# Modulated attention on eight cores: batch 0's keys chunk by chunk, with fewer warm-up products and a reordered opening

## The edit

TensorE makes 3 warm-up products in place of 9 behind the first half of the styles. `first_keys` takes one chunk at a time: chunk 0 for all four head groups, then chunk 1 for one group after the other with the small products between them, then chunks 2 and 3. `style_o` is made in two halves, the first ahead of the last group's chunks 2 and 3, and its wait asks for three head groups that ScalarE has taken out instead of four. ScalarE and VectorE take out the first two head groups before they split batch 1's input, and VectorE forms `demod_ko` earlier.

```diff
--- before.py
+++ after.py
@@ -348,15 +348,17 @@
                                                 cond[:, k, 0:B], start=(k == 0), stop=(k == SC - 1))
                 last.then_inc(s["style_k_ps"], 1)
 
-            def style_o(bank):
-
-                pe.wait_ge(s["kt_act"], C)
-                pe.wait_ge(s["aff_o_loaded"], DMA)
-                for c in range(C):
+            def style_o(bank, half):
+
+                if half == 0:
+                    pe.wait_ge(s["kt_act"], C - 1)
+                    pe.wait_ge(s["aff_o_loaded"], DMA)
+                for c in range(2 * half, 2 * half + 2):
                     for k in range(SC):
                         last = nc.tensor.matmul(bank[:, B * c:B * c + B], aff_o[:, k, P * c:P * c + P],
                                                 cond[:, k, 0:B], start=(k == 0), stop=(k == SC - 1))
-                last.then_inc(s["style_o_ps"], 1)
+                if half == 1:
+                    last.then_inc(s["style_o_ps"], 1)
 
             def partial_rows(bank, chunks, columns, rows):
 
@@ -394,19 +396,21 @@
                 else:
                     pe.wait_ge(s["o_out"], o - FIRST_O + 1)
 
-            def first_keys(p, half):
-
-                bank = bank_of(p) if half == 0 else late_bank(p)
+            def first_keys(p, i):
+
+                bank = bank_of(p) if i < 2 else late_bank(p)
+                if p == 0:
+                    pe.wait_ge(s["wk_act"], i + 1)
+                    pe.wait_ge(x0_loaded[i], DMA)
                 for hh in range(HC):
-                    for i in range(2 * half, 2 * half + 2):
-                        if p == 0 and hh == 0:
-                            pe.wait_ge(s["wk_act"], i + 1)
-                            pe.wait_ge(x0_loaded[i], DMA)
-                        for g in range(G):
-                            last = nc.tensor.matmul(bank[32 * g:32 * g + 32, P * hh:P * hh + P],
-                                                    wk_of[:, i, P * p + D * hh:P * p + D * hh + D],
-                                                    xs[:, 0, i, P * g:P * g + P], start=(i % 2 == 0), stop=(i % 2 == 1))
-                last.then_inc(s["half_ps" if half == 0 else "proj_ps"], 1)
+                    for g in range(G):
+                        last = nc.tensor.matmul(bank[32 * g:32 * g + 32, P * hh:P * hh + P],
+                                                wk_of[:, i, P * p + D * hh:P * p + D * hh + D],
+                                                xs[:, 0, i, P * g:P * g + P], start=(i % 2 == 0 and hh == 0), stop=(i % 2 == 1 and hh == HC - 1))
+                if i == 1:
+                    last.then_inc(s["half_ps"], 1)
+                elif i == C - 1:
+                    last.then_inc(s["proj_ps"], 1)
 
             def projection(p):
                 kind, b, c, half = ITEMS[p]
@@ -483,23 +487,27 @@
 
             warm_up(ps_s[:, 1, :], 4)
             style_k(ps_v[:, 0, :], 0)
-            warm_up(ps_s[:, 1, :], 9)
-            first_keys(0, 0)
+            warm_up(ps_s[:, 1, :], 3)
+            for p in range(C):
+                first_keys(p, 0)
             style_k(ps_v[:, 0, :], 1)
-            first_keys(1, 0)
+            first_keys(0, 1)
             pe.wait_ge(s["factors_k"], 4)
             pe.wait_ge(s["wk_squared"], C)
             partial_rows(ps_v[:, 1, :], C, style_sq[:, 0, :, :], wk_sq)
-            first_keys(2, 0)
+            first_keys(1, 1)
             sum_parts(1, C, ex[:, 0, :], ps_s[:, 0, :], "var_k_ps")
-            first_keys(3, 0)
+            first_keys(2, 1)
             turn_variance(ps_s[:, 1, :])
-            first_keys(0, 1)
-            first_keys(1, 1)
-            first_keys(2, 1)
+            first_keys(3, 1)
+            for p in range(C - 1):
+                for i in range(2, C):
+                    first_keys(p, i)
+            style_o(ps_a[:, 0, :], 0)
             pe.wait_ge(s["factors_k"], 9)
-            first_keys(3, 1)
-            style_o(ps_a[:, 0, :])
+            for i in range(2, C):
+                first_keys(C - 1, i)
+            style_o(ps_a[:, 0, :], 1)
             projection(C)
             projection(C + 1)
             pe.wait_ge(s["factors_o"], 2)
@@ -694,18 +702,20 @@
             parts_out(1, ps_v[:, 1, :], ex[:, 0, :])
             for i in range(C):
                 weight_high(wk, wk_t, i, "wk_hi")
-            for i in range(2):
-                split_x(1, i)
             act.wait_ge(s["turned_k_ps"], 1)
             nc.scalar.activation(root_of_k[:, :, :].rearrange("p h b -> p (h b)"), ps_s[:, 1, 0:H * B],
                                  ACT.Sqrt).then_inc(s["root_k"], 1)
             act.wait_ge(s["factors_k"], 5)
             nc.scalar.activation(root_of_ko[:, :, :], var_k[:, :, :], ACT.Sqrt).then_inc(s["root_ko"], 1)
-            for i in range(2, C):
-                split_x(1, i)
             act.wait_ge(s["factors_k"], 9)
-            for p in range(C):
-                first_keys_out(p)
+            first_keys_out(0)
+            first_keys_out(1)
+            split_x(1, 0)
+            split_x(1, 1)
+            first_keys_out(2)
+            split_x(1, 2)
+            split_x(1, 3)
+            first_keys_out(3)
             act.wait_ge(s["wo_loaded"], DMA)
             act.wait_ge(s["factors_ko"], 4)
             project_out(C)
@@ -890,18 +900,21 @@
                 dve.wait_ge(s["style_k_ps"], half + 1)
                 styles(0, ps_v[:, 0, :], slice(2 * half, 2 * half + 2), "factors_k", 2 * half + 1)
             add_eps(var_k[:, :, :], ps_s[:, 0, :], "var_k_ps", "factors_k")
-            for i in range(2):
+            for i in range(3):
                 weight_low(wk, wk_t, i, "wk_hi", "wk_lo")
             inverse_root(ps_s[:, 1, 0:H * B].rearrange("p (h b) -> p h b", h=H), root_of_k[:, :, :], demod_k[:, :, :],
                          "root_k", "factors_k", 5)
             dve.wait_ge(s["factors_k"], 9)
-            for i in range(2, C):
-                weight_low(wk, wk_t, i, "wk_hi", "wk_lo")
-            for i in range(C):
-                split_low("k", 1, i)
-            for p in range(C):
-                first_keys_out(p)
+            weight_low(wk, wk_t, 3, "wk_hi", "wk_lo")
             inverse_root(var_k[:, :, :], root_of_ko[:, :, :], demod_ko[:, :, :], "root_ko", "factors_ko", 0)
+            first_keys_out(0)
+            first_keys_out(1)
+            split_low("k", 1, 0)
+            split_low("k", 1, 1)
+            first_keys_out(2)
+            split_low("k", 1, 2)
+            split_low("k", 1, 3)
+            first_keys_out(3)
             dve.wait_ge(s["style_o_ps"], 1)
             styles(1, ps_a[:, 0, :], slice(0, C), "factors_o", 1)
             for i in range(C):
```

## The computation

```python
B, N, F, S = 32, 512, 512, 256          # 16 heads of 32
def modulated_linear(x, s, aff_w, aff_b, w, b):
    style = s @ aff_w.T + aff_b
    w_mod = w[None, :, :] * style[:, None, :]
    demod = jax.lax.rsqrt(jnp.sum(w_mod * w_mod, axis=2) + 1e-8)
    w_mod = w_mod * demod[:, :, None]
    return jnp.einsum('bni,boi->bno', x, w_mod) + b
kx = modulated_linear(x, s, k_aff_w, k_aff_b, k_w, k_b).reshape(B, N, 16, 32)
q = k = v = kx
scores = jnp.einsum('bnhd,bnjd->bnhj', q, k) / math.sqrt(32)   # among the 16 heads of one token
out = jnp.einsum('bnhj,bnjd->bnhd', softmax(scores), v).reshape(B, N, F)
return x + modulated_linear(out, s, o_aff_w, o_aff_b, o_w, o_b)
```

## Baseline

| what | us |
|---|---|
| time, median of 3 runs (lowest to highest) | 169.04 (168.68 to 172.02) |
| the profiled execution's own time | 169.06 |
| its span on core 7, the slowest | 167.3 |
| spans of the cores 0 to 7 | 165.9, 161.6, 165.5, 162.9, 166.1, 164.6, 164.4, 167.3 |
| mean granted clock of cores 1, 3 and 7 | 1.000, 0.990, 0.969 |
| TensorE busy on core 7 | 153.2 (92%) |
| first product of `scores(0)`, cores 1, 3, 7 | 45.47, 48.13, 51.40 |
| DMA busy share on core 7, 5 to 20 us | 0.90 to 1.04 |

### Its profile

One profiled execution on the slowest core, in us unless ns is written; L12 is line 12 of the kernel. 1 busy time (PEld: TensorE's weight loads), 2 busy tenths in 40 slices (PEclk: granted clock), 3 DMA queues, 4 the chain that ended last, 5 costly groups with the idle time before them and its releaser, 6 DMA issues.

```text
span 167.3 us, 6948 instructions; the slowest of 8 cores (161.6 to 167.3 us)
## 1 busy us (share of the span) xinstructions
PE 153.2 (92%) x3106; PEld 127.2 (76%) x3106; DVE 94.3 (56%) x156; ACT 87.5 (52%) x141; POOL 86.0 (51%) x94
## 2 busy tenths in 40 slices
PE   7999599999999999787999989699969998999992
PEld 5788398977588888576787778587857876888992
DVE  2000034999375778273534584584975848559831
ACT  3114804921996834959148749367573659342100
POOL 8252000750004775997686886939329181699000
PEclk9999858987999999999999999999999999999999
DMA  5799920044840950557185175852275630354624
GB/s 95 208 349 281 338 83 4 4 148 110 192 185 24 228 129 7 129 125 210 49 217 144 29 172 144 236 154 65 54 229 178 176 134 4 80 138 170 245 85 166
DMA packets 13598, 23.90 MB, mean 143 GB/s; under 512 B 3088, under 2 KB 4336, under 8 KB 13568
## 3 DMA queue, kind: packets, MB, share of 16 engines
q1 hardware_dynamic: 11184, 19.72, 40.7%
q0 software_dynamic: 1568, 2.79, 6.7%
q10 hardware_dynamic: 816, 0.95, 1.9%
HBM read 7.72 MB, written 4.19 MB: 71 GB/s over the span
## 4 chain that ended last, share of the span: by engine, by line
POOL 24%; issue 19%; PE 18%; SPq 6%; DMA 6%; DVE 4%; ACT 3%; POOLq 0%; DVEq 0%; ACTq 0%
PE ps_p L429 11%; POOL prob L959 10%; POOL kt L981 6%; POOL kt_in L201 4%; DVE split L777 4%; PE ps_a L429 3%; SPq L205 3%; POOL oc L209 3%; ACT kt L583 2%; DMA kd<-kt 2%; DMA kt_in<-ks 2%; SPq L212 2%; SPq L201 2%; DMA oc<-ot 1%; PE ps_s L444 1%
## 5 line engine op out<-in xcount | busy, mean ns | idle before, releaser
L959 POOL TENSOR_TENSOR prob<-ex,inv_quad 128x1024 f32<-128x1024 f32 x16 | 30.6, 1932 | 19.4 <-DVE inv_quad L854 18.4
L429 PE MATMUL ps_p<-split,wk 128*128 128x512 f32 x144 | 37.4, 413 | 0.2 <-ACT ks L619 0.2
L429 PE MATMUL ps_p<-split,wo 128*128 128x512 f32 (+1 forms) x168 | 36.0, 366 | 0.7 <-DVE split L777 0.5
L429 PEld LDWEIGHTS ps_p<-split,wk 128*128 128x128 f32 x144 | 27.5, 196 | 7.6 <-issue 0.8
L429 PEld LDWEIGHTS ps_p<-split,wo 128*128 128x128 f32 x168 | 27.9, 188 | 6.3 <-issue 0.7
L864 DVE STREAM_TRANSPOSE pt<-prob 128x1024 f32<-128x1024 f32 x16 | 19.9, 1245 | 21.8 <-POOL prob L959 21.8
L444 PEld LDWEIGHTS ps_s<-kd,kz 128*32 128x32 f32 x1024 | 14.8, 110 | 6.5 <-DMA kd<-kt 5.0
L444 PE MATMUL ps_s<-kd,kz 128*32 128x64 f32 x1024 | 16.2, 220 | 3.3 <-DMA kd<-kt 3.3
L686 ACT ACTIVATE ot<-ps_a 128x512 f32<-128x512 f32 x16 | 16.4, 1133 | 3.8 <-PE ps_a L476 3.8
L201 POOL DMA_DIRECT2D kt_in<-ks x16 | 8.0, 509 | 17.2 <-ACT ks L619 16.7
L777 DVE SCALAR_TENSOR_TENSOR split<-oc,style,split 128x512 fp32r<-128x512 f32 (+1 forms) x20 | 14.8, 804 | 2.3 <-ACT split L543 2.3
(11 more groups left out here) (86 smaller groups left out, 205.8 us busy)
## 6 DMA issues: line engine op xcount, KB each, us to landing
kd<-kt SPq DMA_DIRECT2D x32, 128.0 KB, 2.6
out<-xs SPq DMA_DIRECT2D x16, 256.0 KB, 2.7
xs<-in_x SPq DMA_DIRECT2D x3, 1024.0 KB, 6.8
oc<-ot SPq DMA_DIRECT2D x24, 64.0 KB, 3.0
ks<-in_k_w_t SPq DMA_DIRECT2D x4, 256.0 KB, 6.8
xs<-in_x SPq DMA_DIRECT2D x4, 256.0 KB, 7.2
oc<-in_o_w_t SPq DMA_DIRECT2D x1, 1024.0 KB, 14.0
kt_in<-ks POOLq DMA_DIRECT2D x16, 64.0 KB, 2.6
```

The lines of the kernel that those rows point to most:

```text
L429: last = nc.tensor.matmul(bank, w[:, a, i, P * c:P * c + P], moving, start=(i == 0 and a == d), stop=(i == C - 1 and a == 1))
L959: nc.gpsimd.tensor_tensor(prob[:, q % 2, :, :].rearrange("p n (k j) -> p n k j", j=H), ex[:, r % 2, :].rearrange("p (n j) -> p n j", j=H)[ ...
```

## Expected

TensorE in program order was taken to set the end where the change acts, the rounds inheriting its delay. Earlier keys -2.1, waiting +0.5, so -1.6 us, and about -0.8 us for fewer clock falls gave 166.6 us, range 164.0 to 169.0.

## Measured

Change in run time: +5.9%.

The changed kernel takes 178.69 us (median of 4 runs, 178.02 to 180.59) against 168.89 us for the kernel before: a ratio of 1.059, 95% interval 1.053 to 1.065. It is slower.

What follows compares the result with a forecast made beforehand.

Steps and rivals of the forecast that it cites:

- The early start: Batch 0's first keys on core 7: with six warm-ups removed, they start near 8.3 instead of 10.38 us, 2.1 us earlier.
- The stall on "issue": TensorE's idle at a fixed record, read as instruction fetching: comes 1.5 to 2 us earlier with the earlier start, not removed.
- The sum for the schedule: TensorE's opening: 2.1 us gained by earlier keys, 0.5 us given back in waiting, together -1.6 us.
- The new wait of TensorE for the third group of keys: First half of the output style: ScalarE takes the third group out about when TensorE gets there, 0.5 us of waiting.
- Fewer clock falls, -0.8 us: Behind the "issue" stall: a shorter stall may spare core 7 the 0.50 clock, mean worth about -0.8 us.
- strongest way to slower: Opening: thinner warm-up and new wait on ScalarE bring a clock fall on every core, 171 us; slower by over 2%: 0.06.

## Looking back

### Why the prediction was wrong

**The main cause: TensorE's clock.** The forecast was 166.6 us, from a schedule gain of 1.6 us and 0.8 us for fewer clock falls; the kernel took 178.7 us. In the changed kernel 128 records of dense key products run without a break from about 8.7 us, on both cores of most pairs of neighbours (cores 0 and 1, 2 and 3, and so on) at once. At the end of that run the granted clock of the pair falls from 1.00 to 0.81 and stays there nearly to the end, but for stretches at 0.50. Counted by a core's mean granted clock under 0.85, 18 of 24 pairs fell, in every execution at least one; in a second measurement it was again 18 of 24, against 1 of 28 in the kernel before on the same chip. With zeros as the data of just those 128 records, and every instruction and wait as changed, it was 1 of 24. So the fall answers to the data that the products carry and not to the instructions and waits alone. The Trainium skill, in "TensorE: Matmul & The Clock Gate", Part 1, describes a peak-current limiter that grants 13/16 of the clock (0.8125), depends on the data, and is not set off by zeros; the run on zeros and the 0.81 agree. It also says that the limit takes the whole die; here it took pairs: in one execution cores 2 and 3 had 1.00 and ended at 163.3 and 159.6 us while cores 0 and 1 beside them had 0.81 and ended at 178.8 and 178.3 us. The measurement decides. The Trainium skill, in "Trainium Architecture — The Big Picture", section "The hierarchy (trn2)", has two cores with shared infrastructure as a unit of a die, which fits the pairs.

**Its price.** From the first product of `scores(0)`, the first attention round, to the end, cores 0, 1 and 7 before took 116.0, 116.1 and 115.9 us. Cores 0, 1 and 6 of the changed kernel, at 0.81, took 124.7, 124.7 and 124.9 us. That is 8.7 us in the rounds and the output projections, where 24 wide records take 6.57 us in place of 5.83. The rest of the 9.8 us is lost ahead of the rounds. The run on zeros bounds this from the other side: without the early fall the kernel took 173.43 us, 4.6 us less than the changed kernel beside it, but still 4.2 us more than the kernel before. The fastest of its six executions, 170.34 us, is still above that kernel's 169.22 us. So without this fall the change would not have won either. What the 4.2 us come from is not shown; the traces offer late clock falls, stretches at 0.50, and a new wait of ScalarE for batch 2's input.

**The early start: right, a little less.** It was forecast that removing six warm-ups lets the keys start near 8.3 us, 2.1 us earlier on core 7, bounded by ScalarE's scaled weights. They started at 8.37 to 9.12 us on the fallen cores, waiting for ScalarE or for the input, 1.7 us earlier on core 7.

**The stall on "issue" comes earlier: right.** TensorE stands idle at a fixed record without a visible cause; it was forecast that this would end 1.5 to 2 us earlier and not vanish. Its end had a median of 19.18 us over the eight cores before and 17.43 us after, 1.75 us earlier; it still cost 0.27 to 2.16 us.

**The sum for the schedule: right in its direction up to the rounds, not to the end.** With chunk 0's keys on zeros, where the early fall is away, `scores(0)` began at 46.19 us in the median of the cores, against 48.63 in the first profile of the kernel before, which did not run beside it: 2.4 us earlier. That stands against the whole forecast of 1.6 + 0.8 us, as stretches at 0.50 are in it; it is one execution of each. The new wait of TensorE for the third group of keys, put at 0.5 us, cost 0.72 and 0.22 us on two of its cores. A wait that was not in the sum came with ScalarE's new order: ScalarE reached batch 2's input before the DMA had brought it, on six of eight cores of the changed kernel against one before, and TensorE stood 2.41 us behind it on core 5 and 0.58 us on core 7. In the changed kernel `scores(0)` began at 50.05 us, 1.4 us later than before: the clock had eaten the gain by then.

**Fewer clock falls, -0.8 us: the step that failed.** It counted only falls to 0.50 behind a stall, and took the clock otherwise as given at 1.00. The changed kernel added a different fall, to 0.81, which was in none of the terms and cost 8.7 us on a core. Falls to 0.50 themselves hardly changed: up to `scores(0)` the eight cores together spent 30.7 us at 0.50 before and 27.0 us after. The prediction's strongest way to slower did name the thinner warm-up as a danger, by way of falls to 0.50, at 171 us and with a chance of 6 in 100. The level and the price were wrong, and warm-ups as such were not the shield: the changed kernel with nine of them still lost 10 of 24 pairs and took 179.3 us.

**What the warm-ups do.** With nine, the last one ends at 9.7 to 10.2 us on some cores and at 12.1 to 14.7 us on others: on these the same warm-ups take 5.6 us and more in place of 4.13 us. In two profiled executions that put the partners of six of eight pairs 1.97 us or more apart, and none of those fell at the end of this run. With three, the warm-ups end before the weights and the input are there on 10 of 16 profiled cores of the changed kernel, and there these set the start. Partners that started the 128 records within 0.9 us of each other at full clock fell in ten of ten cases, with a gap ahead or without, with a start anywhere from 8.5 to 13.2 us; the others in none of thirteen. Moving the keys to 10.8 us behind a longer gap gave 180.2 us. The new order is the other half: with nine warm-ups on one chip it lost 10 of 24 pairs where the kernel before lost 1 of 28. A style product between the two halves of the key run cut the falls from 18 to 6 of 24, but it also brought a pause of up to 1.16 us, and which of the two helps isn't shown. With the old order and three warm-ups two of 16 pairs fell, on a chip where the changed kernel was not run.

**Do the partners really start together?** The starts are counted from each core's own first instruction. But the profiled executions hold 18 falls of a pair from 1.00 to 0.81, and in each the records of the two cores, counted in this way, put the fall 0.20 to 0.22 us apart (12.84 and 12.63 us on cores 0 and 1 of the changed kernel, for one). If one signal slows both cores, their first instructions lie only that far apart, and the starts above can be compared.

**What stays open.** That the partners' common start sets the fall off is read from the traces and was not tried: no run staggered them on purpose. It is also open why the kernel before, with 256 unbroken key records near 27 us, rarely falls there, and why in one execution with six warm-ups cores 4 and 5 had 0.81 already ahead of their keys (from 5.8 and 10.9 us, behind which the keys start at 9.49 and 11.44 us) and were given 1.00 again at 37.2 and 37.4 us.

### What to carry to other kernels

On eight cores a dense run of products is not only time to be filled. After a change of TensorE's opening, look at the granted clock of all cores before reading any wait, and count cores near 0.82 over several executions, as one fallen pair sets the time (with the key run split, cores 6 and 7 at 0.82 and 0.83 ended at 175.5 and 171.3 us, the other six at 162.9 to 166.0). Work that is denser, or that starts on both cores of a pair at once, can cost more than the idle time that it removes: here some 2 us won ahead of the rounds against 8.7 us lost in them.

### What the runs showed of the hardware that was not expected

- The granted clock has a level of 0.81, held from 12.8 us to 172.6 us on core 0 of the changed kernel, whose span is 173.9 us. 24 records of 128 x 512 take 6.57 us at it and 5.83 us at 1.00 (12.7% more), and 64 records of 32 x 128 keys 2.31 against 1.95 us.
- It is granted to pairs of neighbouring cores, 0.20 to 0.22 us apart by their own starts, and it depends on the data: 18 of 24 pairs on real data, 1 of 24 on zeros.
- A late fall exists as well: on zeros core 4's clock went to 0.81 at 123.8 us, with `scores(0)` to the end at 120.9 us against 116.2 us on core 1 of the same execution, whose mean clock was 0.999. Six pairs of five kernels fell between 123.1 and 126.8 us, one of them in the old order with three warm-ups.
- The "issue" stall stands at the same count and not at the same work: on all eight cores before and all eight after, it is ahead of TensorE's 219th matmul record, which is another product in the changed kernel.
- Executions and chips differ: the kernel before took 169.24, 173.22 and 169.22 us on three chips, and the changed kernel with nine warm-ups 171.85 us on one and 179.32 us on another. A comparison holds only beside its yardstick on the same chip.
